# Slot table by partition, norm weights folded into the conversion scales, and conversions in eight pieces, in a one-core transformer layer with experts

## The chip, the cores and the metric

The kernel runs on one core of a Trainium2 chip. The metric is the device time of one execution in microseconds (us), the median over runs. Engines: PE (TensorE matmuls, with PEld for its weight loads), DVE (VectorE), ACT (ScalarE), POOL (GpSimd), SP (SyncE, here only an issuer of DMAs). Sixteen DMA engines carry all transfers.

## What is computed

The input `x` has 4 x 1024 tokens of 256 numbers. It is layer-normalised to `xn`, and two branches of `xn` are added to `x`:

```python
xn = _layernorm(x, axis=-1)
x = x + _L0_attn_ref(xn, ...) + _L0_ffn_ref(xn, ...)

# attention branch: gated linear attention in chunks of 64, then a dense MLP
h = _rms(xn, attn_norm_w)
q, k, v = (h @ Wq, h @ Wk, h @ Wv)
glog = jax.nn.log_sigmoid(h @ Wgk1 @ Wgk2 + bgk2) / 16
o = _gla_chunk(q, k, v, glog, 4)
o = _rms(o, gnorm_w) * (g_out * jax.nn.sigmoid(g_out))      # g_out = h @ Wg
x2 = o @ Wo + xn
n = _rms(x2, mlp_norm_w)
attn = x2 + jax.nn.silu(n @ W_gate) * (n @ W_up) @ W_down

# expert branch: 8 experts of hidden size 704, the top 2 for each token
xe = rms_norm(xn, norm_scale)
scores = xe @ w_router.T
_, ids = jax.lax.top_k(scores, 2)
c = take_along_axis(softmax(scores), ids)
ffn = sum_k c_k * expert[ids_k](xe) + xn
```

## The kernel before

**Precision.** A matrix product is made of three fp16 matmuls (`three`, lines 1321 to 1325): high times high, high times low, low times high, where a number's high part is its fp16 rounding after a scale and the low part is the rest. So each weight matrix is scaled by a factor set from its largest absolute value, converted to fp16 on ACT (high), and the rest is taken on DVE (low).

**Stage 1, 32 tiles of 128 tokens** (`body` on each engine). Layer norm, projections, the chunked attention and its output. The weights of this stage lie side by side in `w1r` in three sections (`SECT`): the gate matrix `Wgk1 @ Wgk2` (128 columns, made by PE in PSUM), `Wq Wk Wv Wg` (768 columns) and the router (8 columns), for two halves of the 256 inputs (`KD` = 2). The RMS norm's weights belong to the inputs, so they are multiplied into the rows of these matrices. Before tile 2 can be projected, the head of the stage runs once: DVE multiplies the norm weights into `w1r` (lines 1086 to 1088), takes the maxima of the three sections (`pw`, line 1091, and `pw3`, line 1094), PE spreads them over the partitions (line 1333), DVE makes the scales (`fw3`, line 1108), ACT converts three sections (`w1h`, line 717) and DVE takes the rests (`w1l`, line 1118). PE waits for all three sections before its first projection (line 1352). Inside tile 2, DVE has a reduction of the first expert-size weight (`stage_u`, line 910) that waits for that load.

**Stage 2, 16 dense units of 256 tokens** (`step`, `i` below `DU` = 16): the dense MLP of the attention branch. In a step PE transposes unit i, computes the up and gate products of unit i-1 and the down product of unit i-2; ACT moves the down product of unit i-3 into `yo` (line 843), and POOL adds it to the output with an accumulating DMA (line 669). `yo` has two buffers: ACT waits for the accumulating DMA of unit i-5. Beside it, the weights of the eight experts are loaded through two staging buffers (`stage_u` 1408 KB and `stage_d` 704 KB for each), scaled and converted. SP issues these loads and the units' inputs `xg` in one written order, in which an odd unit's input follows right behind a `stage_u`.

**The routing.** While stage 2 runs, each token's two choices get a slot: DVE counts (`places`), POOL computes the slot numbers (`slots`, one instruction after another in `chain`). A table `meta` in DRAM of 9088 entries of 8 bytes (token number and probability) is filled once at the start with padding (line 504), and each slot's entry is written by an indirect DMA of POOL, 64 of them with 128 entries each (line 683), placed in the steps 5 to 14 of POOL: eight in each of steps 5 and 6, six in each of steps 7 to 14. In DRAM slot s stands at row s, which is `(j p)`: j is the tile of 128 slots, p the partition. When all 64 have landed, SP reads the table into `meta_sb` with p on the partitions (line 481), in runs of 8 bytes.

**Stage 3, 40 routed units** of 256 or 128 slots: POOL gathers their rows by the numbers in `meta_sb` (lines 632 to 640), PE runs the chosen expert, POOL adds the results to the output by indirect DMAs (line 672). POOL's step 15 waits for `meta_sb` and gathers the first routed unit, which PE transposes at the start of its step 16.

The order of work on each engine is the order in which the code is written; semaphores (`wait_ge`) tie the engines together.

## Time and profile before

| | |
|---|---|
| median of 3 runs | 931.36 us (929.62 to 935.37) |
| the profiled execution's own time | 934.24 us |
| its span, first to last instruction | 932.2 us, so 2.0 us lie around it |
| mean granted TensorE clock | 0.968 of full speed |
| PE busy | 837.1 us (90%) |
| DVE, ACT, POOL busy | 626.9, 535.4, 519.2 us |
| DMA | 65.38 MB in 64128 packets |

The shares of busy time are means over stages with different limits. PE's first transposes of stage 2 stand at 273.4 us of the span, those of stage 3 at 493.4 us. A row of a timeline gives start, duration, engine, line, operation and, in brackets, the idle time before it and what ended that.

### The profile page before, as it was taken

The numbers are of one execution on the slowest core, as the hardware profiler recorded it, in microseconds if no ns is written. First come the engines' busy times: TensorE is split into PE (matmuls) and PEld (weight loads), VectorE is DVE, ScalarE is ACT, GpSimd is POOL, SyncE is SP. The second block draws the span as 40 slices with busy tenths as digits, with TensorE's granted clock in tenths as the row PEclk, the third lists the DMA queues.
The fourth block names the chain that finished last, engine by engine and source line by source line (L and its number), as shares of the span: only waits on it lengthen the run. The fifth ranks groups of instructions, "written<-read, shape, count | busy, mean of one in ns | idle before, by whom it ended". The sixth has DMA issues, their size and how long they took to land.

```text
span 932.2 us, 27140 instructions
## 1 busy us (share of the span) xinstructions
PE 837.1 (90%) x8679; PEld 705.6 (76%) x8680; DVE 626.9 (67%) x1571; ACT 535.4 (57%) x1185; POOL 519.2 (56%) x655
## 2 busy tenths in 40 slices
PE   1688999989867898979977999999999999999995
PEld 1456766767647787869966898888888888888995
DVE  4789989989986799869984544444444444444783
ACT  2567878878736365646664555555555555555663
POOL 4257767777731068757725355555555555554673
PEclk9899999999978798999998999999999999999998
DMA  9433222225201325998972222222222222222320
GB/s 124 90 104 98 77 81 74 68 69 166 94 24 36 129 60 109 122 129 145 139 49 51 52 48 44 46 45 45 44 45 46 47 46 46 45 45 36 47 38 4
DMA packets 64128, 65.38 MB, mean 70 GB/s; under 512 B 18736, under 2 KB 59216, under 8 KB 64048
## 3 DMA queue, kind: packets, MB, share of 16 engines
q1 hardware_dynamic: 43152, 41.54, 20.5%
q0 software_dynamic: 20192, 22.05, 16.1%
q8 instruction: 42, 0.69, 0.3%
q10 hardware_dynamic: 704, 0.79, 0.2%
q14 instruction: 38, 0.31, 0.1%
HBM read 38.91 MB, written 26.35 MB: 70 GB/s over the span
## 4 chain that ended last, share of the span: by engine, by line
PE 54%; issue 17%; POOL 12%; DVE 7%; DMA 6%; ACT 1%; SPq 1%; POOLq 0%; DVEq 0%; ACTq 0%
PE bank L1323 16%; PE bank L1325 16%; PE bank L1324 16%; POOL rhp L540 3%; DMA xg<-rows 3%; DMA stage_u<-in_wup 3%; PE bank L1479 2%; POOL qbd L572 2%; POOL og L550 2%; POOL xs L567 2%; DVE hid L1247 1%; PE bank L1536 1%; PE bank L1535 1%; POOL b_sb L556 1%; DVE wall L949 1%
## 5 line engine op out<-in xcount | busy, mean ns | idle before, releaser
L1323 PE MATMUL bank<-xT_h,wall 128*128 128x256 f16 x1034 | 285.3, 276 | 10.2 <-DVE hid L1247 10.2
L1324 PE MATMUL bank<-xT_l,wall 128*128 128x256 f16 x1034 | 285.0, 276 | 0.0
L1325 PE MATMUL bank<-xT_h,wall 128*128 128x256 f16 x1034 | 284.9, 275 | 0.0
L1247 DVE SCALAR_TENSOR_TENSOR hid<-bank,usc,sg 128x512 f32<-128x512 f32 (+1 forms) x120 | 82.8, 690 | 132.1 <-PE bank L1325 93.3
L1323 PE MATMUL bank<-wall,hT_h 128*128 (+1 forms) x515 | 140.7, 273 | 0.5 <-DVE hT_h L1229 0.5
L1324 PE MATMUL bank<-wall,hT_h 128*128 (+1 forms) x515 | 140.6, 273 | 0.0
L1325 PE MATMUL bank<-wall,hT_l 128*128 (+1 forms) x515 | 140.5, 273 | 0.0
L672 POOL DMA_INDIRECT out_x<-yo,ids x71 | 113.7, 1601 | 31.8 <-issue 30.1
L1323 PEld LDWEIGHTS bank<-xT_h,wall 128*128 (+1 forms) x1034 | 102.4, 99 | 23.2 <-DVE hid L1247 11.0
L826 ACT ACTIVATE hT_h<-hid 128x512 f16<-128x512 f32 (+1 forms) x168 | 99.4, 592 | 28.9 <-DVE hid L1247 27.5
L1325 PEld LDWEIGHTS bank<-xT_h,wall 128*128 (+1 forms) x1034 | 102.4, 99 | 12.9
L1324 PEld LDWEIGHTS bank<-xT_l,wall 128*128 (+1 forms) x1034 | 102.4, 99 | 12.8
L1236 DVE SCALAR_TENSOR_TENSOR xT_l<-bank,xT_h 128x512 f16<-128x512 f32 (+1 forms) x56 | 36.3, 648 | 93.9 <-ACT xT_h L849 93.4
L863 ACT ACTIVATE sg<-bank,usc 128x512 f32<-128x512 f32 (+1 forms) x80 | 51.2, 640 | 79.5 <-PE bank L1325 76.0
L640 POOL DMA_INDIRECT xg<-rows,idg x71 | 77.4, 1090 | 23.5 <-issue 22.5
L683 POOL DMA_INDIRECT meta<-pairs,slot_i x64 | 73.7, 1151 | 19.5 <-issue 19.5
L637 POOL COPY usc<-ext 128x2 f32 x40 | 16.9, 423 | 114.7 <-DVE hid L1247 113.8
L1225 DVE TENSOR_TENSOR hT_l<-hid,hT_h 128x512 f16<-128x512 f32 (+1 forms) x112 | 71.5, 638 | 0.0
L843 ACT ACTIVATE yo<-bank,ysc 128x256 f32<-128x256 f32 x71 | 30.2, 470 | 63.7 <-PE bank L1536 63.4
L540 POOL TENSOR_TENSOR rhp<-rh,half 128x4 f32<-128x4 f32 x32 | 32.5, 1015 | 48.9 <-DVE rh L977 48.8
L1323 PEld LDWEIGHTS bank<-wall,hT_h 128*128 128x128 f16 x515 | 50.5, 98 | 6.7 <-issue 0.7
L1325 PEld LDWEIGHTS bank<-wall,hT_l 128*128 128x128 f16 x515 | 50.5, 98 | 5.9
(258 smaller groups left out, 2150.5 us busy)
## 6 DMA issues: line engine op xcount, KB each, us to landing
stage_u<-in_wup SPq DMA_DIRECT2D x9, 1408.0 KB, 9.8
stage_d<-in_wdn SPq DMA_DIRECT2D x9, 512.0 KB, 9.1
xin<-in_x SPq DMA_DIRECT2D x32, 128.0 KB, 2.2
rows<-xr SPq DMA_DIRECT2D x32, 128.0 KB, 1.9
rows<-n_sb SPq DMA_DIRECT2D x32, 128.0 KB, 1.7
out_x<-b_sb SPq DMA_DIRECT2D x32, 128.0 KB, 1.8
xg<-rows SPq DMA_DIRECT2D x16, 256.0 KB, 10.7
out_x<-yo POOLq DMA_DIRECT2D x16, 256.0 KB
```

Of the source, the lines that this page charges most:

```text
L540: g.tensor_tensor(rhp[:], rh[:], half[:], ALU.pow).then_inc(sem("rhp_ready"), 1)
L640: g.indirect_dma_start(out=xg[:, x_.q, a, :], out_offset=None, in_=rows, in_offset=bass.IndirectOffsetOnAxis(ap=idg[:, x_.q, a:a + 1], axi ...
L672: g.indirect_dma_start(out=out, out_offset=bass.IndirectOffsetOnAxis(ap=ids[:, w.q, a:a + 1], axis=0), in_=yo[:, w.q, a, :], in_offset=Non ...
L683: g.indirect_dma_start(out=meta, out_offset=bass.IndirectOffsetOnAxis(ap=slot_i[:, m_, k:k + 1], axis=0), in_=pairs[:, m_, k, :], in_offse ...
L826: s.activation(hT_h[:, m_.q, 2 * n:2 * n + 2, 0:w], hid[:, g_, 0:2 * w].rearrange("p (c n) -> p c n", c=2), ACT.Copy).then_inc(sem("hth_re ...
L863: s.activation(sg[:, g_, 0:2 * w], gb[:, 0:2 * w], ACT.Silu, scale=gs_).then_inc(sem("sg_ready"), 1)
L1225: v.tensor_tensor(hT_l[:, m_.q, 2 * n:2 * n + 2, 0:w], hid[:, g_, 0:2 * w].rearrange("p (c n) -> p c n", c=2), hT_h[:, m_.q, 2 * n:2 * n + ...
L1236: v.scalar_tensor_tensor(xT_l[:, q, :, 0:w], bank[0][:, 0:2 * w].rearrange("p (k n) -> p k n", k=KD), XS, xT_h[:, q, :, 0:w], ALU.mult, AL ...
L1247: v.scalar_tensor_tensor(hid[:, g_, 0:2 * w], vb[:, 0:2 * w], vs, sg[:, g_, 0:2 * w], ALU.mult, ALU.mult).then_inc(sem("h_ready"), 1)
L1323: m.matmul(outp, hi, whi, start=first, stop=False, skip_group_check=True)
L1324: m.matmul(outp, hi, wlo, start=False, stop=False, skip_group_check=True)
L1325: return m.matmul(outp, lo, whi, start=False, stop=last, skip_group_check=True)
```

## The change

Four things change.

1. **The slot table** is laid out by partition: slot s = 128 j + p stands at row 71 p + j. The fill and the read then move 568 contiguous bytes for each partition, in place of 71 runs of 8 bytes. POOL computes the row from the slot with five more instructions in `slots` (the additions of 12582912 round to a whole number).
2. **The indirect writes** of the table stand eight in each of POOL's steps 5 to 12 in place of eight, eight, and six in each of steps 7 to 14.
3. **The head of stage 1.** The maxima are taken of the raw weights, for each half of the inputs, and multiplied by the absolute norm weights afterwards; the norm weights go into the scales of the conversions (`fwk`, one column for each section and half). The multiplications of lines 1086 to 1088 go; a copy of the gate matrix out of PSUM takes their place behind `pw3`. PE's gate product waits only for its own two loads (`gk_in`).
4. **Eight pieces.** The conversion and the rests are cut into eight pieces (section by half, the columns of v and g apart and last). PE starts its projections behind six pieces and waits for the last two in front of the v and g product.

A wait on `etab_ready` is also added in `bring`, for a value that DVE itself wrote in stage 2.

```diff
+        PIECE = [(g_, c0, c1, k) for g_, c0, c1 in ((0, 0, P), (1, P, 3 * P), (2, 3 * P + 2 * DV, 3 * P + 2 * DV + E), (1, 3 * P, 3 * P + 2 * DV)) for k in range(KD)]
...
-                sp.dma_start(dst, src).then_inc(sem("weights_late") if src is bgk2 or src is mnw else wsem, 16)
+                sp.dma_start(dst, src).then_inc(sem("weights_late") if src is bgk2 or src is mnw else sem("gk_in") if src is wgk1t or src is wgk2 else wsem, 16)
...
-            sp.dma_start(meta_sb[:], meta.rearrange("(j p) c -> p j c", p=P)).then_inc(sem("meta_in"), 16)
+            sp.dma_start(meta_sb[:], meta.rearrange("(p j) c -> p j c", p=P)).then_inc(sem("meta_in"), 16)
...
-            g.dma_start(meta.rearrange("(j p) c -> p j c", p=P), padm[:]).then_inc(sem("meta_set"), 16)
+            g.dma_start(meta.rearrange("(p j) c -> p j c", p=P), padm[:]).then_inc(sem("meta_set"), 16)
...
+                chain(g.tensor_scalar(jrow[:], slf[:], 1.0 / P, -(P - 1) / (2.0 * P), ALU.mult, ALU.add))
+                chain(g.tensor_scalar(jrow[:], jrow[:], 12582912.0, None, ALU.add))
+                chain(g.tensor_scalar(jrow[:], jrow[:], 12582912.0, float(1 - P * MT), ALU.subtract, ALU.mult))
+                chain(g.tensor_scalar(slf[:], slf[:], float(MT), None, ALU.mult))
+                chain(g.tensor_tensor(slf[:], slf[:], jrow[:], ALU.add))
                 g.tensor_copy(slot_i[:], slf[:]).then_inc(sem("slots_ready"), 1)
...
-                if 5 <= i < DU - 1:
+                if 5 <= i < 5 + NT // 4:
...
-                    first = 3 * (i - 5) + min(i - 5, 2)
-                    for m_ in range(first, first + (4 if i < 7 else 3)):
+                    first = 4 * (i - 5)
+                    for m_ in range(first, first + 4):
...
-            act.wait_ge(sem("fw_ready"), 1)
-            for g_, (c0, c1) in enumerate(SECT):
-                s.activation(w1h[:, :, c0:c1], w1r[:, :, c0:c1], ACT.Copy, scale=fw3[:, g_:g_ + 1]).then_inc(sem("w1_hi"), 1)
+            act.wait_ge(sem("fw_ready"), 3)
+            for g_, c0, c1, k in PIECE:
+                s.activation(w1h[:, k, c0:c1], w1r[:, k, c0:c1], ACT.Copy, scale=fwk[:, g_, k:k + 1]).then_inc(sem("w1_hi"), 1)
...
-            dve.wait_ge(wsem, 16 * 7)
+            dve.wait_ge(wsem, 16 * 5)
+            v.tensor_scalar(aneg[:], anw_sb[:], -1.0, None, ALU.mult).then_inc(sem("nabs_ready"), 1)
+            v.tensor_scalar(nneg[:, 1, :], fnw_sb[:], -1.0, None, ALU.mult).then_inc(sem("nabs_ready"), 1)
+            dve.wait_ge(sem("nabs_ready"), 2)
+            v.tensor_tensor(aabs[:], aneg[:], anw_sb[:], ALU.max).then_inc(sem("nabs_ready"), 1)
+            v.tensor_tensor(nabs[:, 1, :], nneg[:, 1, :], fnw_sb[:], ALU.max).then_inc(sem("nabs_ready"), 1)
+            for g_ in (1, 2):
+                c0, c1 = SECT[g_]
+                v.tensor_reduce(pw[:, g_, :], w1r[:, :, c0:c1], AX, ALU.max, apply_absolute_value=True).then_inc(sem("pw_steps"), 1)
             dve.wait_ge(sem("gk_done"), 2)
-
-            for k in range(KD):
-                v.tensor_scalar(w1r[:, k, 0:DK], bank[0][:, k * DK:(k + 1) * DK], anw_sb[:, k:k + 1], None, ALU.mult).then_inc(sem("w1_steps"), 1)
-                v.tensor_scalar(w1r[:, k, CQ:CR], w1r[:, k, CQ:CR], anw_sb[:, k:k + 1], None, ALU.mult).then_inc(sem("w1_steps"), 1)
-                v.tensor_scalar(w1r[:, k, CR:CO], w1r[:, k, CR:CO], fnw_sb[:, k:k + 1], None, ALU.mult).then_inc(sem("w1_steps"), 1)
-            dve.wait_ge(sem("w1_steps"), 3 * KD)
-            for g_, (c0, c1) in enumerate(SECT):
-                v.tensor_reduce(pw[:, g_, :], w1r[:, :, c0:c1], AX, ALU.max, apply_absolute_value=True).then_inc(sem("pw_steps"), 1)
+            gk_ = bank[0][:, 0:KD * DK].rearrange("p (k n) -> p k n", k=KD)
+            v.tensor_reduce(pw[:, 0, :], gk_, AX, ALU.max, apply_absolute_value=True).then_inc(sem("pw_steps"), 1)
+            dve.wait_ge(sem("nabs_ready"), 4)
             dve.wait_ge(sem("pw_steps"), 3)
+            v.tensor_tensor(pw[:, 0:2, :], pw[:, 0:2, :], rep(aabs[:], 1, 2), ALU.mult).then_inc(sem("pw_steps"), 1)
+            v.tensor_tensor(pw[:, 2, :], pw[:, 2, :], nabs[:, 1, :], ALU.mult).then_inc(sem("pw_steps"), 1)
+            dve.wait_ge(sem("pw_steps"), 5)
+            v.tensor_reduce(pw3[:], pw[:], AX, ALU.max).then_inc(sem("pw_ready"), 1)
+            v.tensor_copy(w1r[:, :, 0:DK], gk_).then_inc(sem("w1_steps"), 1)
             dve.wait_ge(sem("weights_late"), 16 * 5)
...
-            v.tensor_scalar(fw3[:], ia3[:], WS, None, ALU.mult).then_inc(sem("fw_ready"), 1)
+            dve.wait_ge(sem("w1_steps"), 1)
+            for g_, nw in enumerate((anw_sb, anw_sb, fnw_sb)):
+                v.tensor_scalar(fwk[:, g_, :], nw[:], ia3[:, g_:g_ + 1], WS, ALU.mult, ALU.mult).then_inc(sem("fw_ready"), 1)
...
-            for g_, (c0, c1) in enumerate(SECT):
-                dve.wait_ge(sem("w1_hi"), g_ + 1)
-                v.scalar_tensor_tensor(w1l[:, :, c0:c1], w1r[:, :, c0:c1], fw3[:, g_:g_ + 1], w1h[:, :, c0:c1], ALU.mult, ALU.subtract).then_inc(sem("w1_lo"), 1)
+            for n_, (g_, c0, c1, k) in enumerate(PIECE):
+                dve.wait_ge(sem("w1_hi"), n_ + 1)
+                v.scalar_tensor_tensor(w1l[:, k, c0:c1], w1r[:, k, c0:c1], fwk[:, g_, k:k + 1], w1h[:, k, c0:c1], ALU.mult, ALU.subtract).then_inc(sem("w1_lo"), 1)
...
-            pe.wait_ge(wsem, 16 * 7)
+            pe.wait_ge(sem("gk_in"), 16 * 2)
...
-                        pe.wait_ge(sem("w1_lo"), 3)
+                        pe.wait_ge(sem("w1_lo"), 6)
...
+                    if i == 2:
+                        pe.wait_ge(sem("w1_lo"), 8)
```

On DVE, the head of stage 1 before; the three multiplications (lines 1086 to 1088) stand twice, once for each half, and this is the second half up to the maximum `pw3` (printed as `pw_59`):

```order
L1086 TENSOR_SCALAR w1r<-bank,anw_sb 128x128
L1087 TENSOR_SCALAR w1r<-w1r,anw_sb 128x768
L1088 TENSOR_SCALAR w1r<-w1r,fnw_sb 128x8
L1091 TENSOR_REDUCE pw<-w1r 128x2 [waits w1_steps]
L1091 TENSOR_REDUCE pw<-w1r 128x2 x2
L1094 TENSOR_REDUCE pw_59<-pw 128x3 [waits weights_late,pw_steps]
```

And the same place now, from the first instruction behind the wait for the weights:

```order
L1092 TENSOR_SCALAR aneg<-anw_sb 128x2 [waits weights_loaded]
L1093 TENSOR_SCALAR nneg<-fnw_sb 128x2
L1095 TENSOR_TENSOR aabs<-aneg,anw_sb 128x2 [waits nabs_ready]
L1096 TENSOR_TENSOR nabs<-nneg,fnw_sb 128x2
L1099 TENSOR_REDUCE pw<-w1r 128x2 x2
L1102 TENSOR_REDUCE pw<-bank 128x2 [waits gk_done]
L1105 TENSOR_TENSOR pw<-pw,aabs 128x4 [waits pw_steps,nabs_ready]
L1106 TENSOR_TENSOR pw<-pw,nabs 128x2
L1108 TENSOR_REDUCE pw_59<-pw 128x3 [waits pw_steps]
L1109 COPY w1r<-bank 128x2x128
```

The six multiplications of whole matrices are gone from in front of `pw3`, six operations on two or four columns stand there, the wait for PE's gate product moved behind the two reductions of loaded weights, and the copy of the gate matrix moved behind `pw3`.

On POOL, the end of the slot numbers and the steps 4 to 7 before (line 669 is the addition of a dense unit to the output, line 683 the writes of the table):

```order
L599 TENSOR_TENSOR slf<-eqm 128x32 [waits ch_steps]
L600 CAST slot_i<-slf 128x64 [waits ch_steps]
L669 DMA out_x<-yo 128x2x256 [waits y_ready] x2
L683 DMA meta<-pairs,slot_i 9088x2 [waits slots_ready,meta_set]
L683 DMA meta<-pairs,slot_i 9088x2 x7
L647 MEMSET wall 64x6x256 [waits row_out1,base_out0,n_out1,n_out0,base_out1,row_out0,fill_out,base_ready,slots_ready,og1_ready,etab_ready,n_ready,wo_done]
L669 DMA out_x<-yo 128x2x256 [waits y_ready]
L683 DMA meta<-pairs,slot_i 9088x2 x8
L669 DMA out_x<-yo 128x2x256 [waits y_ready]
L683 DMA meta<-pairs,slot_i 9088x2 x6
```

And now, from the last of the five added instructions:

```order
L608 TENSOR_TENSOR slf<-slf,jrow 128x64 [waits ch_steps]
L609 CAST slot_i<-slf 128x64 [waits ch_steps]
L678 DMA out_x<-yo 128x2x256 [waits y_ready] x2
L692 DMA meta<-pairs,slot_i 9088x2 [waits slots_ready,meta_set]
L692 DMA meta<-pairs,slot_i 9088x2 x7
L656 MEMSET wall 64x6x256 [waits row_out1,base_out0,n_out1,n_out0,base_out1,row_out0,fill_out,base_ready,slots_ready,og1_ready,etab_ready,n_ready,wo_done]
L678 DMA out_x<-yo 128x2x256 [waits y_ready]
L692 DMA meta<-pairs,slot_i 9088x2 x8
L678 DMA out_x<-yo 128x2x256 [waits y_ready]
L692 DMA meta<-pairs,slot_i 9088x2 x8
```

From step 7 on, two more writes of the table stand between two additions, and behind step 12 there are none.

## Rows read from the trace of the kernel before

**Rows 1.** The page's chain that ended last: shares of the span by engine

```profile
PE 54%; issue 17%; POOL 12%; DVE 7%; DMA 6%; ACT 1%; SPq 1%; POOLq 0%; DVEq 0%; ACTq 0%
```

**Rows 2.** Timeline of PE, 0 to 24 us (start, duration, engine, line, operation)

```profile
9.17 1.22 PE L1329 MATMUL bank<-gk_sb 16*128 16x128 f32 x4 [9.17 <-DMA fnw_sb<-in_fnw]
...
23.70 0.27 PE L1323 MATMUL bank<-xh,w1h 128*128 128x128 f16 x1 [4.08 <-DVE w1l L1118]
```

**Rows 3.** Timeline of DVE, 9 to 33 us

```profile
10.51 0.35 DVE L1086 TENSOR_SCALAR w1r<-bank,anw_sb 128x128 f32<-128x128 f32 x1 [5.65 <-PE bank L1329]
...
12.48 2.15 DVE L1091 TENSOR_REDUCE pw<-w1r 128x2 f32<-128x256 f32 x3
14.67 0.16 DVE L1094 TENSOR_REDUCE pw<-pw 128x3 f32<-128x6 f32 x1
...
17.69 0.17 DVE L1108 TENSOR_SCALAR fw<-ia 128x3 f32<-128x3 f32 x1
...
21.20 2.35 DVE L1118 SCALAR_TENSOR_TENSOR w1l<-w1r,fw,w1h 128x256 f16<-128x256 f32 x3
...
30.51 1.62 DVE L910 TENSOR_REDUCE pm<-stage_u 128x1 f32<-128x1408 f32 x1 [2.11 <-DMA stage_u<-in_wup]
32.04 0.34 DVE L1077 SCALAR_TENSOR_TENSOR qe<-bank,qsc,eb 128x128 f32<-128x128 f32 x1
```

**Rows 4.** Timeline of ACT, 0 to 33 us

```profile
30.32 0.29 ACT L782 ACTIVATE eb<-bs 128x128 f32<-128x128 f32 x1
```

**Rows 5.** GB/s that the DMAs moved, 0 to 40 us in slices of 1 us

```profile
GB/s 0 8 150 389 167 199 259 207 112 119 37 45 76 74 148 102 126 163 216 96 42 54 71 44 78 103 121 85 192 274 355 269 147 38 8 131 0 0 16 0
```

**Rows 6.** Landing of the nine `stage_u` loads, by their tile

```profile
DMA to landing us min/median/max: 7.0/9.8/23.5
```

**Rows 7.** DMA issues of the page (KB each, us from issue to landing)

```profile
meta<-padm POOLq DMA_DIRECT2D x1, 71.0 KB, 27.5
meta_sb<-meta SPq DMA_DIRECT2D x1, 71.0 KB, 8.2
```

**Rows 8.** The chain, 470 to 496 us (start, us, what)

```profile
472.21 0.97 POOL meta L683
...
488.48 0.29 POOL idg L632
...
490.59 2.77 DMA xg<-rows,idg
```

**Rows 9.** SP's waits, 300 to 520 us (total, times, longest us)

```profile
SPq L481 <- DMA meta<-pairs,slot_i: 13.9, 1, 13.9
```

**Rows 10.** PE's waits, 300 to 520 us (total, times, longest us)

```profile
PE bank L1479 <- DMA xg<-rows,idg: 8.7, 2, 6.8
PE bank L1479 <- DMA xg<-rows: 7.5, 2, 5.7
```

**Rows 11.** Window 494 to 497 us (length, busy PE, PEld, DVE, ACT, POOL, PEclk, DMA, GB/s)

```profile
494.00:497.00 3.00, 3.00 (x16) 2.20 (x15) 0.69 (x1) 0.60 (x1) 0.00 (x0) 0.50 0.48 71
```

**Rows 12.** The chain, 300 to 540 us: one dense input, and PE's transposes

```profile
373.67 28.35 DMA xg<-rows
...
415.05 0.44 PE bank L1479 x4
...
450.00 0.44 PE bank L1479 x4
```

**Rows 13.** Timeline of POOL: two additions, with eight table writes between them

```profile
363.69 1.34 POOL L669 DMA_DIRECT2D out_x<-yo  x1
...
376.62 1.33 POOL L669 DMA_DIRECT2D out_x<-yo  x1
```

**Rows 14.** Timeline of ACT: the copies into `yo` that waited for additions

```profile
387.73 0.84 ACT L843 ACTIVATE yo<-bank,ext 128x256 f32<-128x256 f32 x2 [4.52 <-remote]
...
401.94 0.84 ACT L843 ACTIVATE yo<-bank,ext 128x256 f32<-128x256 f32 x2 [4.96 <-DMA out_x<-yo]
```

**Rows 15.** GB/s that the DMAs moved, 346 to 356 us in slices of 0.25 us

```profile
GB/s 21 0 0 12 119 233 356 453 258 225 338 451 338 406 406 473 383 428 383 451 338 338 320 211 213 156 229 299 234 205 197 193 201 193 193 201 193 186 128 38
```

More of the change, by code:

```diff
@@ L179, in program @@
         ia3 = over("ia3", [P, 3])
-        fw3 = over("fw3", [P, 3])
+        fwk = over("fwk", [P, 3, KD])
+        aneg = over("aneg", [P, KD])
+        aabs = over("aabs", [P, KD])
         ew3 = over("ew3", [P, 3])
@@ L275, in program @@
         slf = over("slf", [P, NT, TOPK])
+        jrow = over("jrow", [P, NT, TOPK])
         iota_e = over("iota_e", [P, E])
@@ L1089, in _ @@
-            dve.wait_ge(sem("w1_steps"), 3 * KD)
-            for g_, (c0, c1) in enumerate(SECT):
-                v.tensor_reduce(pw[:, g_, :], w1r[:, :, c0:c1], AX, ALU.max, apply_absolute_value=True).then_inc(sem("pw_steps"), 1)
-            dve.wait_ge(sem("pw_steps"), 3)
-            dve.wait_ge(sem("weights_late"), 16 * 5)
-            v.tensor_reduce(pw3[:], pw[:], AX, ALU.max).then_inc(sem("pw_ready"), 1)
-            for n, w in enumerate((mnw_sb, fnw_sb)):
-                v.tensor_scalar(nneg[:, n, :], w[:], -1.0, None, ALU.mult).then_inc(sem("nabs_ready"), 1)
-                dve.wait_ge(sem("nabs_ready"), 2 * n + 1)
-                v.tensor_tensor(nabs[:, n, :], nneg[:, n, :], w[:], ALU.max).then_inc(sem("nabs_ready"), 1)
+            dve.wait_ge(wsem, 16 * 5)
@@ new lines, in _ @@
+            dve.wait_ge(sem("pw_steps"), 5)
+            v.tensor_reduce(pw3[:], pw[:], AX, ALU.max).then_inc(sem("pw_ready"), 1)
+            v.tensor_copy(w1r[:, :, 0:DK], gk_).then_inc(sem("w1_steps"), 1)
+            dve.wait_ge(sem("weights_late"), 16 * 5)
+            v.tensor_scalar(nneg[:, 0, :], mnw_sb[:], -1.0, None, ALU.mult).then_inc(sem("nabs_ready"), 1)
+            dve.wait_ge(sem("nabs_ready"), 5)
+            v.tensor_tensor(nabs[:, 0, :], nneg[:, 0, :], mnw_sb[:], ALU.max).then_inc(sem("nabs_ready"), 1)
@@ L1114, in _ @@
             body(0, 1, 1)
-            dve.wait_ge(sem("fw_ready"), 1)
-            for g_, (c0, c1) in enumerate(SECT):
-                dve.wait_ge(sem("w1_hi"), g_ + 1)
-                v.scalar_tensor_tensor(w1l[:, :, c0:c1], w1r[:, :, c0:c1], fw3[:, g_:g_ + 1], w1h[:, :, c0:c1], ALU.mult, ALU.subtract).then_inc(sem("w1_lo"), 1)
+            dve.wait_ge(sem("fw_ready"), 3)
+            for n_, (g_, c0, c1, k) in enumerate(PIECE):
+                dve.wait_ge(sem("w1_hi"), n_ + 1)
+                v.scalar_tensor_tensor(w1l[:, k, c0:c1], w1r[:, k, c0:c1], fwk[:, g_, k:k + 1], w1h[:, k, c0:c1], ALU.mult, ALU.subtract).then_inc(sem("w1_lo"), 1)
             for i in range(2, 2 * U):
@@ L1205, in bring @@
             def bring(g):
+                if g == 0:
+                    dve.wait_ge(sem("etab_ready"), 1)
                 c0 = g % 3 * 4 * P
```

## The prediction

> **What bounds the kernel now.** I first read the chain that ended last: PE holds 54% of it, and the waits are in the parts that the change does not touch as well as in the three that it does [rows 1]. So I went to timelines and waits of three places. The profiled execution took 934.24 us, 2.0 us more than its span and 0.3% more than the median of 931.36. The sum below is made against 934.24, and its difference is then taken from the median. About what a measurement can tell from no change is 1%, 9.3 us.
>
> The head of stage 1. The gate product starts at 9.17, when the last small weight has landed [rows 2]. DVE waits for it until 10.51, then multiplies until 12.48, reduces for 2.15 and has `pw3` at 14.67; the scale stands at 17.69, the rests begin at 21.20 and take 2.35 [rows 3]. Only then, at 23.70, PE starts its first projection [rows 2]. The reader is to see one serial chain there, with nothing beside it.
>
> A load behind it. DVE then stands 2.11 us for the first `stage_u`, starts on it at 30.51 and reaches `qe` at 32.04 [rows 3]. This load took 23.5 us, the median of the nine 9.8 [rows 6]. In the same stretch the filling of the table was on its way for 27.5 us [rows 7], and the DMAs' rate lay at 37 to 216 GB/s in the slices 10 to 27, and at 192 to 355 in the four after it [rows 5]. I read from this that the fill's 9088 short runs hold up everything else. That is inferred from their time together, not shown.
>
> The end of stage 2. POOL's last table write starts at 472.21 and ends at 473.2, the read of the table takes 8.2 us [rows 7], POOL goes on at 488.48, and the gather lands at 493.4 [rows 8]. So the read was issued near 480.3, 7.1 us after the last write. SP had waited 13.9 us by then [rows 9], so it was there at 466.4. PE stood 6.8 us for the gather [rows 10], and ran at half its clock in 494 to 497 afterwards [rows 11].
>
> Within stage 2, PE stood 7.5 us in two waits for dense inputs, the longest 5.7 [rows 10]; that input took 28.35 us from 373.67 on [rows 12]. ACT stood 4.52 and 4.96 us in front of two copies into `yo` [rows 14], the second for an addition's DMA, the first by the code for the same. So the DMA queues were behind in steps 7 to 9.
>
> **The change part by part.**
>
> *Head.* From 9.17: six operations on a few columns at up to 0.16 each (that of `pw3` is the nearest row) give some 0.75 with their waits, four of them ahead of the reductions; the reductions stay 2.15 (one now from PSUM). `pw3` comes at 9.17 + 0.75 + 2.15 = 12.07 in place of 14.67, which is 2.6 earlier. The gate product's 1.22 us lie beside the reductions, and the copy out of PSUM beside PE's spreading. Two more scale columns cost 0.15: 2.45 is left. Eight pieces for three are five more instructions on ACT and on DVE. ACT's 128-column row takes 0.29 [rows 4], most of it fixed, so I charge 0.16 for each, 0.8 together; for DVE 0.12, 0.6 together. But PE waits for six pieces, 784 of 1808 columns: 2.35 x 784/1808 + 0.5 = 1.5 in place of 2.35. PE starts 2.45 - 0.8 + 0.85 = 2.5 us earlier. The last two pieces, some 1.4 us, lie beside the projections of q, k, gate and router.
>
> *The load.* All that follows moves by 2.5, and the 2.11 us stop goes if `stage_u` has landed by 28.40 - 2.5 = 25.9; from its issue (30.5 - 23.5 = 7.0) that is 19 us against a median of 9.8, so I take it as landed. Next late is ACT's `eb`, which ends at 30.61 - 2.5 = 28.1 [rows 4]. So `qe` comes at 28.15 in place of 32.04: 3.9. The fill may also have held up the small weights before 9.17 (0 to 1.5); I take 0.5. Term: -4.4. Bounds: 0, when the load stays as late as now, and -5.4.
>
> *The read of the table.* The last write now stands in step 12, two steps earlier. Three steps of PE lie between 415.05 and 450.00 [rows 12], 11.65 each, so the last write ends near 473.2 - 23.3 = 450, with the delays below near 456. Even with 14 us to land and the old 8.2 for the read (the nearest row for 128 longer runs is the gather's 2.77 [rows 8]) and 4.9 from there to the gathered rows, they are there by 483, against 486.6, when PE asks. SP is free at 466.4, with the loads of the last expert issued ahead of it. So 6.8 goes, and the wait for the last dense input (7.5 - 5.7 = 1.8) goes with the writes that ran beside it. The half clock behind the 6.8 us would give up to 1.5 back; DVE's weight work runs close behind PE there, so I take 0.7. Term: -9.3, bounds -5 and -10.1. What is late next is unit 17's gather, which moves along, as its wait hangs on PE's step 16.
>
> *Five more operations on POOL.* The nearest row of POOL is the 0.29 copy at 488.48 [rows 8]; with the chain's waits some 2 us, at most 3.5. They delay the first table write and the additions queued behind it. Their cover is the slack of the writes; if that is gone the cost stands in the next term.
>
> *Eight writes in each step.* An addition and eight writes took POOL 376.62 - 363.69 = 12.93 us [rows 13], against PE's 11.65. So in steps 7 to 12 POOL falls behind by up to 1.3 a step, and its additions with it. On the DMA side the loads ran at 338 to 473 GB/s before the first write at 351 and at 186 to 201 some two us later [rows 15]: back-to-back writes, one in (12.93 - 1.6)/8 = 1.4 us, take about half of the engines' time, 0.7 us each. Twelve writes come forward, 8.5 us of DMA time, into the steps in which the queues are already behind; the two steps that they leave had slack. In the time of the 5.7 us wait four or five more writes lie, 3.2 us. The rest comes out in waits for additions or is absorbed. I take two thirds of 8.5, +5.5. Bounds: -7.1, if the jam goes altogether (5.7 and some 1.4 of slow clock), and +15.3: the two copies of rows 14 started 14.2 us apart, with one addition and eight writes between, and six steps at that pace cost 6 x (14.2 - 11.65). The forecast lies nearer to the row at 351 than to either end.
>
> *The rest.* The wait on `etab_ready` costs nothing, as DVE wrote that value two hundred us before.
>
> Sum: -4.4 - 9.3 + 5.5 = -8.2: 926.0 for this execution, 923.2 from the median.
>
> **The rivals.**
>
> The writes crowd out the step. At the only place where an addition and eight writes stood in one step beside loads, the queue needed 14.2 us for them, more than PE's step. If that holds in six steps, 15.3 stands in place of 5.5: +1.6, 933.0, slower than before. It decides once a step's writes and addition take (13.7/6 =) 2.3 us more than 11.65. Against it: at that place the queue was also filling up, and POOL itself brings no more than one such set in 12.93.
>
> The Trainium skill speaks for it: by "DMA: Bandwidth & Descriptors", section "Queues, rings and completion order", each DMA engine goes round the queues that have work, one packet at a time. By that rule a short write costs a load a turn, and closer writes cost the loads more; the sum would be this rival's 933. The halved rate of rows 15 agrees with it in kind.
>
> The writes get cheaper. Before, consecutive slots of an expert were neighbouring 8 bytes in DRAM; now they are 568 bytes apart. If the writes were slow because they fell on the same piece of memory, the jam goes: -7.1 for +5.5, so -20.8, 910.6. For it: the fill, whose neighbouring partitions wrote neighbouring bytes, took 27.5 us for as many runs as the read did in 8.2 [rows 7]. Against it: nothing separates writing as such from neighbourhood.
>
> The same page of the Trainium skill, section "Specifications", says that an engine does a read-modify-write below 512 bytes. By that rule each 8-byte write costs what it did wherever it falls, and the time is the forecast's. No row here separates the two.
>
> The first load stays late, because its own bulk is what fills the queues: 0 in place of -4.4, 927.6. For it: the other loads of that stretch (zero rows, `stage_d`) stay. Against it: the later eight with their traffic needed a median of 9.8.
>
> **How the numbers follow.** Forecast 0.60 with its own range of 918 to 930, crowding 0.12, cheaper writes 0.20, late load 0.08. Over 1% faster is below 922: all of the cheaper writes and 0.24 of the forecast, 0.44. Over 1% slower is above 940.7: a third of the crowding, 0.04. The rest, 0.52, is within 1%. The range goes from 911, the cheaper writes' time, to 932, which leaves out half of each of the two outer cases, 0.16, and little more.
>
> **What would show it.** PE's first projection at 21.2 or earlier, with `qe` at 28.2 and no wait of DVE for `stage_u`: the head is right. The table's fill and read landing in a few us, and PE's first routed transposes without a wait: the end is right. Dense inputs and ACT's copies waiting longer in steps 8 to 13: the crowding's size. The forecast is wrong if the fill is gone and `stage_u` still lands near 30; if the read's 6.8 us come back as a wait for something else at the same place; or if the waits of PE for dense inputs vanish.

## The result and the profile after

The changed kernel takes 909.26 us (median of 4 runs, 907.1 to 911.69) against 932.42 of the kernel before beside it (929.62 to 935.37): a ratio of 0.9752, 95% interval 0.9711 to 0.9793, 23.2 us faster by the medians. The forecast was 923.2 with a range of 911 to 932, so the time lies below the range; the rival of cheaper writes gave 910.6. The profiled executions took 908.54 us (span 906.8) and, before, 934.24, which lies above its median, so the two traces are 25.7 us apart.

The chain that ended last, shares by engine; DMA holds 1% of it, where it held 6% [rows 1]:

```profile
PE 60%; issue 15%; POOL 12%; DVE 8%; ACT 2%; DMA 1%; POOLq 0%; SPq 0%; DVEq 0%; ACTq 0%
```

The head, in DVE's timeline of the changed kernel (start, duration, engine, line, operation):

```profile
8.74 0.17 DVE L1092 TENSOR_SCALAR aneg<-anw_sb 128x2 f32<-128x2 f32 x1 [3.91 <-DMA fnw_sb<-in_fnw]
...
9.16 1.82 DVE L1099 TENSOR_REDUCE pw<-w1r 128x2 f32<-128x1536 f32 x2
10.90 0.41 DVE L1102 TENSOR_REDUCE pw<-bank 128x2 f32<-128x256 f32 x1
...
11.69 0.16 DVE L1108 TENSOR_REDUCE pw<-pw 128x3 f32<-128x6 f32 x1
...
19.47 3.00 DVE L1135 SCALAR_TENSOR_TENSOR w1l<-w1r,fwk,w1h 128x128 f16<-128x128 f32 x8
...
25.91 1.61 DVE L919 TENSOR_REDUCE pm<-stage_u 128x1 f32<-128x1408 f32 x1
28.08 0.35 DVE L1086 SCALAR_TENSOR_TENSOR qe<-bank,qsc,eb 128x128 f32<-128x128 f32 x1 [0.56 <-ACT eb L791]
```

and in PE's:

```profile
21.29 0.27 PE L1342 MATMUL bank<-xh,w1h 128*128 128x128 f16 x1 [4.33 <-DVE w1l L1135]
```

`pw3` stands at 11.69 in place of 14.67, PE's first projection at 21.29 in place of 23.70, the reduction of `stage_u` waits for no load, and `qe` comes at 28.08 behind ACT's `eb` in place of 32.04 [rows 2, 3]: 3.96 us, and 28.15 was forecast. The small weights let DVE start at 8.74, where PE's gate product had waited for them until 9.17.

The table's fill and read, KB each and us from issue to landing (27.5 and 8.2 before [rows 7]):

```profile
meta<-padm POOLq DMA_DIRECT2D x1, 71.0 KB, 4.9
meta_sb<-meta SPq DMA_DIRECT2D x1, 71.0 KB, 4.9
```

PE's waits from 300 to 520 us (us in total, times, longest). The line for dense inputs is gone, and so are ACT's waits in front of `yo` for additions; for gathered rows one wait of 2.0 us is left, that of unit 17 [rows 10, 14]:

```profile
PE bank L1342 <- DVE hid L1266: 10.2, 3, 5.3
PE bank L1500 <- DMA xg<-rows,idg: 2.0, 1, 2.0
PE bank L1500 <- issue: 1.7, 1, 1.7
PE bank L1342 <- DVE ogT_l L1068: 1.6, 1, 1.6
```

The stretch around the first transposes of unit 17, whose gather PE waits for. PE holds its full clock, where it stood at 0.50 (1.2 GHz) behind the longer wait [rows 11] (length, busy PE, PEld, DVE, ACT, POOL, PEclk, DMA share, GB/s):

```profile
483.00:486.00 3.00, 2.45 (x22) 2.25 (x23) 0.85 (x2) 0.99 (x2) 2.01 (x5) 1.00 0.70 93
```

Where the time went is read from the starts of PE's transposes in the two chains (start, duration). Before:

```profile
360.60 0.44 PE bank L1479 x4
...
402.07 1.12 PE bank L1479 x4
...
493.40 1.12 PE bank L1479 x4
...
509.07 0.63 PE bank L1479 x4
```

After:

```profile
353.98 0.44 PE bank L1500 x4
...
388.93 0.44 PE bank L1500 x4
...
400.28 0.44 PE bank L1500 x4
...
435.24 0.44 PE bank L1500 x4
...
483.55 0.66 PE bank L1500 x4
```

The row at 360.60 answers to that at 353.98, that at 402.07 to 388.93, 415.05 and 450.00 of [rows 12] to 400.28 and 435.24, and 509.07 to 483.55. So the changed kernel is 6.6 us ahead at the start of step 6, 13.1 and 14.8 ahead at the starts of steps 9 and 10, the same 14.8 at the start of step 13, and 25.5 at the second routed unit. In pieces: 4.0 in the head, some 2.7 between the head and step 6, 8.1 where dense inputs were late, 10.8 at the end of stage 2. The second piece is not tied to the new layout: in the trace of before PE transposed at half clock at 317 us (four in 1.06 us in place of 0.60) and waited 3.2 us for `ogT_l` in place of 1.6; the half clock stands also in the trace of e1 below, which has the layout, and is missing in that of e3, which has not.

The DMA queues from 340 to 420 us show what made the difference in stage 2 (packets, MB, share of 16 engines' time; q1 carries the loads, q0 POOL's writes and additions). Before:

```profile
q1 hardware_dynamic: 4399, 7.73, 60.7%
q0 software_dynamic: 2807, 1.70, 18.7%
```

After:

```profile
q1 hardware_dynamic: 5558, 10.03, 37.8%
q0 software_dynamic: 3153, 1.86, 18.5%
```

A packet of the loads took 0.607 x 16 x 80 us / 4399 = 177 ns before and 87 ns now. This mean mixes two sizes. In the packet records of the two traces, load packets of 1024 and 5632 bytes took 52 and 251 ns before from 340 to 350 us, ahead of the first table write, and 117 and 498 over the whole stretch; now they take 53 and 251. Their medians are 46 and 215 ns in both kernels, so most packets are as quick as ever and some are held up for long: 306 of the 3328 small ones took over 200 ns before, 59 of 4166 now.

The table writes themselves are q0's packets of 64 bytes, 16 to an instruction. In this stretch they held the engines for 18 us before (544 packets) and for 11 us now (641). So the price of the old writes stands for the most part not in their own packets but in those of the loads beside them.

### The profile page after: what moved, and what is told of

Same layout as the page of the kernel before. It is cut to its first block, busy times and chain, and to the rows that moved or that the text cites. A ratio compares the mean times of both kernels' runs of the same rounds, so it can differ in the third digit from the quotient of the medians.

```text
span 906.8 us, 27156 instructions
## 1 busy us (share of the span) xinstructions
PE 831.4 (92%) x8679; PEld 701.2 (77%) x8680; DVE 627.8 (69%) x1577; ACT 536.6 (59%) x1190; POOL 517.4 (57%) x660
## 4 chain that ended last, share of the span: by engine, by line
PE 60%; issue 15%; POOL 12%; DVE 8%; ACT 2%; DMA 1%; POOLq 0%; SPq 0%; DVEq 0%; ACTq 0%
PE bank L1342 18%; PE bank L1343 18%; PE bank L1344 18%; POOL rhp L544 3%; PE bank L1500 3%; POOL qbd L576 2%; POOL og L554 2%; POOL xs L571 2%; DVE hid L1266 1%; PE bank L1557 1%; PE bank L1556 1%; POOL b_sb L560 1%; DVE pm L919 1%; DVE hT_l L1244 1%; DMA fnw_sb<-in_fnw 1%
```

## The experiments

Theory A: 8-byte writes that fall close together in DRAM slow the transfers beside them, and the new layout keeps them apart. Theory B, the forecast: a write costs the same wherever it falls. Two numbers tell the kernels apart. One is the rest, the median less the start of `qe`: the head and the first load act ahead of `qe`, and the rest is what lies behind. The other is the mean time of a packet of q1 from 340 to 420 us, as worked out above.

| kernel | median | profiled run | `qe` at | rest | q1 packet, ns | ratio to before (95%) |
|---|---|---|---|---|---|---|
| before | 930.66 | 934.24 | 32.04 | 898.6 | 177 | |
| changed | 909.26 | 908.54 | 28.08 | 881.2 | 87 | 0.9752 (0.9711-0.9793) |
| e1 layout alone | 912.63 | 913.58 | 29.43 | 883.2 | 82 | 0.9792 (0.9767-0.9818) |
| e2 schedule alone | 926.52 | 917.58 | 31.34 | 895.2 | 162 | 0.9946 (0.9909-0.9982) |
| e3 head alone | 930.25 | 927.94 | 31.39 | 898.9 | 165 | 0.9991 (0.9970-1.0012) |
| e4 fill alone | 928.28 | 929.85 | 30.04 | 898.2 | 180 | 0.9978 (0.9958-0.9999) |
| e5 16 bytes apart | 915.24 | 914.59 | 29.50 | 885.7 | 106 | 0.9826 (0.9770-0.9883) |
| e6 64 bytes | 917.46 | 917.41 | 34.96 | 882.5 | 78 | 0.9856 (0.9800-0.9911) |
| e7 512 bytes | 913.05 | 913.00 | 28.86 | 884.2 | 87 | 0.9799 (0.9748-0.9850) |
| e8 changed, fill in 8 bytes | 913.38 | 911.68 | 31.76 | 881.6 | 81 | 0.9805 (0.9748-0.9863) |
| e9 changed, old steps | 909.27 | 907.60 | 27.56 | 881.7 | 84 | 0.9775 (0.9731-0.9819) |
| e10 changed, old head | 910.88 | 909.78 | 30.26 | 880.6 | 85 | 0.9798 (0.9754-0.9843) |
| e11 before, delayed | 934.20 | 937.92 | 32.51 | 901.7 | 175 | 1.0034 (1.0002-1.0066) |
| e12 changed, maxima first | 906.58 | 907.18 | 25.62 | 881.0 | 83 | 0.9750 (0.9704-0.9796) |
| e13 two strips | 922.17 | 922.18 | 33.23 | 888.9 | 129 | 0.9904 (0.9874-0.9934) |
| e14 four strips | 915.97 | 915.38 | 32.00 | 884.0 | 91 | 0.9854 (0.9794-0.9914) |
| e15 16 strips | 916.96 | 915.09 | 31.76 | 885.2 | 83 | 0.9863 (0.9803-0.9922) |
| e16 32 bytes apart | 919.17 | 919.40 | 35.01 | 884.2 | 78 | 0.9877 (0.9816-0.9938) |
| e17 strips in 256 bytes | 925.59 | 929.68 | 31.73 | 893.9 | 133 | 0.9904 (0.9872-0.9936) |

Each ratio is to the kernel before on the same chip, whose median lay between 930 and 934.5 over the groups of runs; the first row has its median beside e1 to e4. `qe` and the packet's time are those of the one profiled execution and the median is that of all, so a rest is good to a few us at best. The profiled execution lies within 4.1 us of the median everywhere except in e2, where it is the fastest of ten, 8.9 us below it.

**e1**, the layout alone (the diffs below are abridged, with comments added):

```diff
-meta.rearrange("(j p) c -> p j c", p=P)   # fill and read
+meta.rearrange("(p j) c -> p j c", p=P)   # and the five operations in slots()
```

> The kernel before with the table laid out by partition (fill, read, and POOL's five operations for the row); writes in the old steps, old head. Theory A, neighbourhood: 8-byte writes that fall beside each other in DRAM slow every transfer next to them, so with rows 568 bytes apart the jam of steps 7 to 9 goes (5.7 us of PE's wait and what stands behind it), the first stage_u no longer holds DVE (2.1 us), the read takes 5 us in place of 8.2 and the last writes land sooner, so most of the 6.8 us go too: 912 to 918 us, no wait of PE for a dense input over 1 us. Theory B, the writes cost the same wherever they fall (my forecast): only the fill's 2.1 us and the read's 3.3 us go: 925 to 927, with the 5.7 us wait still there.

912.63, and no wait of PE for a dense input: theory A's number. The old steps of the writes and the old head are still in it, and the wait for the first gather is gone all the same (the 2.0 us are unit 17's):

```profile
PE bank L1329 <- DVE hid L1253: 10.2, 3, 5.3
PE bank L1329 <- DVE ogT_l L1065: 2.1, 1, 2.1
PE bank L1485 <- DMA xg<-rows,idg: 2.0, 1, 2.0
PE bank L1485 <- issue: 1.7, 1, 1.7
```

**e2**, the schedule alone:

```diff
-first = 3 * (i - 5) + min(i - 5, 2)
+first = 4 * (i - 5)                       # four tiles in each of steps 5 to 12
```

> The kernel before with eight writes in each of POOL's steps 5 to 12 alone; old layout, old head. Theory B (forecast, cost wherever the writes fall): 9.3 us at the end of stage 2 go, 5.5 come back as crowding: 926 to 930. Theory A (neighbourhood): the rows still neighbour each other, so the jam stays and has twelve more writes in it: waits of PE for dense inputs of 8 to 20 us in place of 7.5, and 926 to 940. A third theory, C: the jam came from the order of the writes and the loads and not from the layout; then this schedule alone removes it: 915 to 920.

926.52, 5.0 us less than before by the ratio (1.7 to 8.5), which theory B gives and theory A does not exclude. The ten executions spread from 917.58 to 930.79, and the profiled one is the fastest. PE's waits of this trace:

```profile
PE bank L1479 <- DMA xg<-rows: 3.3, 2, 1.8
PE bank L1479 <- DMA xg<-rows,idg: 2.6, 2, 1.8
```

In this execution the wait for the first gather is down from 6.8 us to 0.8, as forecast (1.8 is unit 17's), and the loads stay slow: 162 ns, and four waits of ACT for additions, 12.5 us. Waits for dense inputs did not grow to the 8 to 20 us that theory A gave for this kernel; what they are in the slower executions is not shown. Theory C's 915 to 920 holds for two of the ten executions and not for the median, and as the loads are slow even in one of those two, the schedule did not free the queues.

**e3**, the head and the pieces alone (the diff's parts 3 and 4), and **e4**, the fill alone:

```diff
-v.tensor_scalar(w1r[:, k, CQ:CR], w1r[:, k, CQ:CR], anw_sb[:, k:k + 1], None, ALU.mult)   # e3
+v.tensor_scalar(fwk[:, g_, :], nw[:], ia3[:, g_:g_ + 1], WS, ALU.mult, ALU.mult)
...
-g.dma_start(meta.rearrange("(j p) c -> p j c", p=P), padm[:])   # e4
+g.dma_start(meta.rearrange("(p j) c -> p j c", p=P), padm[:])
```

> The kernel before with the raw maxima, the factors in the scales, the separate wait for the gate product and the eight pieces alone; old table. If the first stage_u lands late because of the fill (theory A and my forecast): PE's first projection near 20.7 in place of 23.7, but DVE waits 4 to 5 us for stage_u in place of 2.1, qe stays at 31.5 to 32, and the time is 930 to 932, no change. If the fill does not hold the load up: qe near 29, 928.

> The kernel before with the fill alone in runs of 568 bytes for each partition; the slots' rows, the writes, the read and the head as before. The fill lands in 5 us in place of 27.5, the first stage_u in about 9 in place of 23.5, DVE's 2.1 us go and the small weights may come up to 0.5 earlier: 928.5 to 930. The jam of steps 7 to 9 (5.7 us wait) and the 6.8 us at the end stay by every theory that blames the writes; if they go, the fill itself was their cause in a way that no theory here has.

The head alone is worth nothing that the runs can tell: PE's first projection is at 21.14, and DVE gives the gain back in front of the first load:

```profile
29.85 1.62 DVE L913 TENSOR_REDUCE pm<-stage_u 128x1 f32<-128x1408 f32 x1 [4.01 <-DMA stage_u<-in_wup]
```

This trace has only 0.3 us of PE's waits for dense inputs, though its layout is the old one, its packets take 165 ns and ACT stands 9.5 us in front of `yo`. So PE's wait does not show the jam in every execution; the packets show it in every trace of the old layout.

With the short fill alone DVE's wait is gone, `qe` stands at 30.04 behind ACT, and 2.4 us are saved by the medians; the waits of stage 2 stay. So the head needs the short fill to be worth anything, and the fill does not need the head.

**e5, e6, e7 and e16**, distance alone: the old order, 8-byte runs in fill and read, old steps, and a row every 16, 64, 512 and 32 bytes (S = 2, 8, 64, 4):

```diff
-meta = nc.dram_tensor("meta", (NSLOT, 2), I32, kind="Internal").ap()
+meta = nc.dram_tensor("meta", (NSLOT * S, 2), I32, kind="Internal").ap()
+chain(g.tensor_scalar(slf[:], slf[:], float(S), None, ALU.mult))
```

> The kernel before with each entry of the table in a place of 16 bytes, in the old order (slot s at byte 16 s; one more operation of POOL for it); fill, read and writes are 8-byte runs as before. Layout by partition gave 912.6, so the table's layout decides; this asks at what distance. If two neighbours must share a piece of 64 bytes or of 512 to be slow, nothing changes here: 928 to 932, fill 25 to 28 us, waits of PE for dense inputs and for the first gather as before. If only touching entries are slow: 913 to 921.

> The same with 64 bytes between entries. If neighbours are slow within 64 bytes: the fill, whose neighbouring partitions also wrote neighbouring bytes, falls from 27 us towards 8, the jam goes, and the time is 913 to 921. If within 512 bytes: 928 to 932 and fill as before. If what helped was not distance but that one partition's entries lie together (long runs in the fill and the read): 926 to 931, by the fill's 2.4 us at most, whatever the distance.

> The same with 512 bytes between entries. By neighbourhood, within 64 or within 512 bytes: 913 to 921, no jam. By long runs alone: 926 to 931. If this is slower than 64 bytes apart, a wide table has a cost of its own (its read goes over 4.6 MB), to be seen in the read's landing.

> The kernel before with 32 bytes between entries. With 16 bytes the time was 915.2 and the loads' packets took 106 ns in the mean between 340 and 420 us, against 177 before and 78 with 64 bytes. If the piece is 64 bytes, 32 lies between: 80 to 105 ns, 912 to 917. If the piece is 32 bytes or less it reads like 64: 76 to 88 ns.

All four lose the jam; 16 bytes are nearly enough (106 ns), and 32 suffice (78 ns). By size, packets of 1024 bytes took 65 ns at 16 bytes and 53 at 32, 64, 512 and in the changed kernel, so what lies between 78 and 87 in the table is the mix of sizes. What missed is the fill: it took 24.8, 30.4, 21.6 and 30.4 us at 16, 64, 512 and 32 bytes, so not closeness but the short runs make it long. The read kept its short runs too, 7.0 to 7.2 us, and the long wait for the first gather is gone all the same. In e6 and e16 DVE stood 6.0 us for the first load behind it, which is why they are slower than e5 and e7. The queues of e6 from 340 to 420 us, to be read beside those of before and after above:

```profile
q1 hardware_dynamic: 5504, 8.78, 33.5%
q0 software_dynamic: 3194, 1.88, 18.0%
```

**e8**, the changed kernel with the fill in 8-byte runs:

```diff
-g.dma_start(meta.rearrange("(p j) c -> p j c", p=P), padm[:])
+g.dma_start(meta.rearrange("(j p) c -> p j c", p=P), padm[:])
```

> The changed kernel with the fill in 71 runs of 8 bytes for each partition again, neighbouring partitions writing neighbouring bytes; rows by partition, read, writes and head as changed. The padding comes to stand in other rows, without effect. The fill takes 25 to 28 us again; stage_u lands in 20 or more, DVE waits 4 us for it, and the time is 2.5 to 4.5 us above the changed kernel: 912 to 914. The jam of stage 2 stays away. If the fill does more than hold up the first stage_u, over 914.

913.38 and a wait of 4.7 us for the first load: by the medians the fill is worth 4.1 us under the new head, and `qe` comes 3.7 us later.

**e9**, **e10** and **e11**: the changed kernel with the old steps of the writes, with the old head (the hunks of e3 undone), and the kernel before with five more operations of POOL:

```diff
-first = 4 * (i - 5)                       # e9
+first = 3 * (i - 5) + min(i - 5, 2)
...
+for _ in range(5):                        # e11, ahead of slot_i
+    chain(g.tensor_scalar(slf[:], slf[:], 1.0, None, ALU.mult))
```

> The changed kernel with the writes in the old steps (eight, eight, six in each of the next eight). Theory A (only writes that fall side by side within one instruction are dear, and rows by partition keep them apart): the schedule is worth nothing or little once the layout is there, 909 to 911 against 909.3 of the changed kernel; the read is issued two steps later but still ahead of the gather's need. Theory B of the forecast (eight writes a step crowd the queues in the new layout too, 5.5 us): 904 to 907. A third: the early last write is still needed for the gather, and PE waits 2 to 7 us more for it: 911 to 916.

> The changed kernel with the old head: multiplied weights, one wait for all small loads, three conversions; new table and schedule. The head alone gave nothing on the old table (930.25 against 930.66), as the first load held DVE. With the fill short it should give what the steps of the head say: qe at 29.4 to 30.0 here in place of 28.08, so 1.4 to 2.0 us: 910.7 to 911.3. If the head is worth nothing here either: 909.3. If head and layout add up by their effects alone (0.4 of the head): 909.7.

> The kernel before with five more operations of POOL in front of the slot numbers (multiplications by 1.0, as many as the new layout needs); table, steps and head as before. By theory A nothing goes: the jam is there, 929 to 933. By a rival of timing (what freed the queues was that the first writes start 2 to 3 us later against the loads, and not where they fall): 913 to 920.

Once the rows lie apart the schedule shows no worth (909.27 against 909.26, though the ratios' intervals leave some us either way), and in both traces PE waits for no dense input and ACT for no addition, so eight writes a step crowd nothing that can be seen. With the old head `qe` comes 2.2 us later and the median is 1.6 us higher, which is within the noise. The delayed kernel is 3.2 us slower, a little above what I gave, with the jam as it was (175 ns): the later start of the writes isn't what freed the queues.

**e13, e14, e15 and e17**: the table as dense as before, with its slots dealt over strips. Only the number written for a slot changes (n strips in B entries, per = B / n; B is 128 and in e17 32), put here as one formula:

```diff
+row = B * (s // B) + per * (s % n) + (s % B) // n   # nine operations in chain
```

> The kernel before with the 128 slots of each tile dealt over two strips of 64 entries (slot 2 a + b of a tile at entry 64 b + a), as the order of the slots inside a tile does not matter to what follows; table dense, fill and read as before, nine more operations of POOL. A slot's next neighbour is then 512 bytes away, but every second slot still touches. In a tile of tokens an expert takes some 32 slots in a row (128 tokens, two choices, eight experts), shared by two write instructions: before and here some four of an instruction's entries fall into each 64 bytes. If what is dear is several entries of one instruction in one small piece of memory: the jam stays, 928 to 934. If what is dear is that consecutive slots follow each other at 8 bytes: no jam, 912 to 918.

> The same with four strips of 32 entries: an expert's 32 slots make four groups of 8 entries, 64 bytes each, with some four entries of an instruction in each. Small piece of 64 bytes or less: jam as before or a little less, 925 to 934. Small piece of 512 bytes: as before. Consecutive slots: 912 to 918.

> The same with 16 strips of 8 entries: an expert's 32 slots make 16 groups of two entries, so an instruction has one entry in a piece of 64 bytes or so, though the table is as dense as before and the fill and the read keep their short runs. Small piece up to 64 bytes: no jam, 912 to 918, dense inputs landing in 5 to 7 us. Small piece of 512 bytes (eight entries of an instruction in one): jam, 928 to 934. If the density of the table as a whole decides: 928 to 934.

> The kernel before with slots dealt over four strips of 8 entries inside each 32 entries (256 bytes) of the table: next neighbour 64 bytes away, every fourth slot touching, but an expert's 32 slots of a tile of tokens stay in the same 256 bytes or two. Over the runs so far the mean time of the loads' packets (340 to 420 us) goes with how many of a tile's slots fall into 256 bytes: 32 gave 162 to 179 ns, 16 gave 128 and 105, eight or fewer 76 to 91. If that number is what counts: 150 to 180 ns here, jam and 926 to 934 us. If it was the length of the touching group (32, 16, 8, two entries gave 176, 128, 91, 82): eight here at most, 80 to 105 ns and 914 to 918.

e15 settles one thing: with fill, read and density of before, the order of the slots inside a tile takes the jam away (83 ns, no wait for a dense input); POOL's nine added operations don't do it, as e13 and e17 have them too and keep waits of 6.6 and 8.8 us for the first gather. Most of my other numbers missed. Two strips gave 129 ns and 922, between the theories (no wait for dense inputs, but 6.6 us for the first gather); four strips 91 ns and 916, which the piece of 64 bytes did not allow; and e17, meant to part the number in 256 bytes (150 to 180 ns) from the length of the touching group (80 to 105), gave 133. The price falls step by step as a tile's entries are moved apart, and no one of these counts gives all its values.

**e12**, a version beyond the change. In the head after the change DVE waits until 8.74 for the small norm weights, though its long reduction needs only the large ones:

```diff
-dve.wait_ge(wsem, 16 * 5)
+dve.wait_ge(sem("big_in"), 16 * 2)        # Wq Wk, loaded first, and Wv Wg
 v.tensor_reduce(pw[:, 1, :], w1r[:, :, c0:c1], AX, ALU.max, apply_absolute_value=True)
...
+dve.wait_ge(wsem, 16 * 3)                 # anw, wr, fnw
```

> A version beyond the change: in the changed kernel's head the maxima of the two large loaded weights no longer wait for the small norm weights, on which they do not depend (own semaphore, DVE reduces Wq Wk Wv Wg and the gate matrix first), and Wq Wk is loaded ahead of the gate's factors. DVE starts its reduction near 6.3 to 7 in place of 9.16 and has pw3 at 9.7 to 10.3 in place of 11.69; qe 1.4 to 2.0 us earlier (26.1 to 26.7), if the first stage_u has landed by then (16 in the changed kernel). 907.2 to 908 against 909.3. If something else in tile 2 is late (ACT's chain or the layer norm of tiles 1 to 3, whose loads stand behind the weights): no change.

```profile
6.12 1.75 DVE L1094 TENSOR_REDUCE pw<-w1r 128x2 f32<-128x1536 f32 x1 [1.22 <-DMA w1r<-in_wqk]
...
9.33 0.16 DVE L1111 TENSOR_REDUCE pw<-pw 128x3 f32<-128x6 f32 x1
...
25.62 0.35 DVE L1087 SCALAR_TENSOR_TENSOR qe<-bank,qsc,eb 128x128 f32<-128x128 f32 x1 [0.48 <-ACT eb L792]
```

`pw3` comes at 9.33, `qe` 2.46 us earlier than in the changed kernel, and the median is 906.58, 2.7 us below it. The two were not timed side by side and their intervals overlap, so the trace shows the gain at `qe` and the times only agree with it.

## Why the prediction was wrong

*The head and the load* held in size. The term was 4.4, and `qe` moved by 3.96. That it came within 0.1 us of the 28.15 in the text is partly luck, as that number leaves out the 0.5 that the term has for the small weights. These came 0.43 earlier, but PE's first projection, at 21.29, missed the sign of 21.2 or earlier: the first six pieces took 1.82 us from the first rest to it, where the text has 1.5. The reading of the fill as what holds up the first load was only inferred; e4 and e8 show it, and e3 shows that without it the head is worth nothing.

*The end of stage 2* held in size: 9.3 forecast, 10.8 in the trace. The reason was half right: in e2's profiled execution the earlier last write alone removes the first gather's wait, but so does the layout alone (e1), and in e9 the old steps cost nothing. The read's 8.2 us were not needed for it: e5 to e7 keep 7.0 to 7.2. The text has the earlier write as the only cause, and with the rows apart it is not needed.

*"Eight writes in each step"* is the step that failed. It took each write's price from the kernel before, 0.7 us of the engines' time, moved twelve writes into steps 7 to 12 and charged 5.5 us. For the old layout the runs allow that: e2, which has the schedule alone, measured 5.0 faster (1.7 to 8.5) where these steps give 9.3 - 5.5 = 3.8. But the layout changed the price itself, and it was not the writes' own time: their packets held 18 us of engine time for 34 writes, 0.03 us of the sixteen engines each, where 0.7 was charged. The loads' packets fell from 177 to 87 ns, the jam of steps 7 to 9 went (8.1 us; its bound in the text was 7.1), and the twelve writes cost nothing that can be seen (e9). That is 13.6 us from the forecast, and the rival of cheaper writes had it, with a chance of 0.20 and as a price on the writes. That its 910.6 is so near the median has some luck in it: the two traces also differ by the 2.7 us ahead of step 6, which no term has.

The evidence named for that rival does not bear on it: the fill's 27.5 us against the read's 8.2 [rows 7] was taken as a sign of closeness, but e5 to e7 have fills of 21.6 to 30.4 us beside reads of 7.0 to 7.2 at any distance. [Rows 15], the loads' rate halved beside the first writes, was a price on the loads, which I booked as the writes' own time and so as fixed. The trace of before could have told these two apart, by the packets above; that the price hangs on where the writes fall, only the experiments could.

The rule drawn from the Trainium skill, page "DMA: Bandwidth & Descriptors", section "Specifications", that below 512 bytes an engine reads, modifies and writes, was used to say that each write costs the same wherever it falls. The runs disagree with that use of it: the same 8-byte writes 16 bytes apart gave 915.2. Whether an engine reads, modifies and writes here, no run shows.

Packets of the loads took 82 to 87 ns with six or eight writes a step (e1, e9 and e10, the changed kernel). The same page of the Trainium skill, section "Queues, rings and completion order", has each engine go round its queues by packets, from which I had the writes cost the loads more the closer they follow; that would have made the changed kernel slower than e9, and the two medians are 0.01 us apart.

## What to carry to other kernels

When a change moves where small writes land, their price has to be taken as unknown: look for it in the packets of the loads beside them, not in their own, and let the layout be a case of its own before adding up a schedule. A gain in a serial head is worth nothing while a load behind it is late; ask what is late next, as e3 shows. Where two parts of a change remove the same wait, their gains don't add.

## What the runs showed of the hardware

- Here 8-byte indirect writes, 128 to an instruction, slowed the loads of another queue by how close together a tile's entries fell: 162 to 180 ns for a packet where some 32 entries that a tile of tokens gives an expert fill 256 bytes in slot order (before, e2, e3, e4, e11), 133 with the slots dealt inside these 256 bytes, 129 with two strips, 106 at 16 bytes apart, 91 with four strips, 78 to 87 beyond that. A part of the packets is held up, and the medians stay. Why, and over what distance, stays open.
- The share of the queue that carries the writes and the additions was 18.7% before and 18.5% after, with fewer packets before (2807 and 3153). In the other kernels it was 18.0 to 21.1% with rows 16 bytes or more apart and 21.6 to 26.3% with the rest (e2, e3, e4, e11, e13 to e15, e17).
- A fill of 71 KB in 9088 runs of 8 bytes took 21.6 to 30.4 us at every distance tried (8 to 512 bytes), and 4.3 to 5.0 us in runs of 568 bytes. The read took 7.0 to 8.5 us in short runs and 1.8 to 5.1 in long ones.
